# Where F reads the square from, and what frees a square's bank

**Profiler page.** How to read it: one execution, slowest core, us unless ns; L and a number is a source line. 1 busy time by engine, 2 the same in 40 slices (tenths; PEclk the granted TensorE clock), 3 DMA queues, 4 the chain that set the end, 5 groups by cost and what they waited for, 6 DMA issues and landing times.

```text
span 1186.7 us, 30593 instructions
## 1 busy us (share of the span) xinstructions
PE 1121.3 (94%) x11200; PEld 1004.1 (85%) x11200; DVE 825.6 (70%) x2368; ACT 727.2 (61%) x2193; POOL 289.8 (24%) x394
## 2 busy tenths in 40 slices
PE   4999999999999999999999999999999999999664
PEld 2998989889898988989898898989889898989443
DVE  2555577777777777777777777777777777767564
ACT  3656485674848567484856748485674848565423
POOL 2101231321313132131313213131321313130321
PEclk9999999999999999999999999999999999999776
DMA  3000000000000000000000000000000000000000
GB/s 146 8 4 9 1 12 1 14 1 12 1 2 9 0 12 0 11 1 2 9 0 12 0 11 1 2 9 0 12 0 11 1 4 3 0 9 1 6 3 3
DMA packets 14154, 10.14 MB, mean 9 GB/s; under 512 B 3616, under 2 KB 13856, under 8 KB 13984
## 3 DMA queue, kind: packets, MB, share of 16 engines
q1 hardware_dynamic: 14112, 9.57, 2.6%
HBM read 8.52 MB, written 1.05 MB: 8 GB/s over the span
## 4 chain that ended last, share of the span: by engine, by line
PE 76%; DVE 11%; ACT 5%; issue 5%; POOL 2%; DMA 0%; DVEq 0%; POOLq 0%; ACTq 0%; SPq 0%
PE core_bank L411 22%; PE core_bank L409 18%; PE layer_bank L421 6%; PE pre_bank L490 4%; ACT A L734 3%; PE layer_bank L663 2%; PE layer_bank L674 2%; DVE F L856 2%; PE layer_bank L574 2%; PE layer_bank L646 2%; PE layer_bank L580 2%; PE pre_bank L459 2%; PE pre_bank L421 1%; DVE moe L1114 1%; PE layer_bank L562 1%
## 5 line engine op out<-in xcount | busy, mean ns | idle before, releaser
L411 PEld LDWEIGHTS core_bank<-F,EE 128*128 128x128 f32 x2560 | 319.1, 191 | 52.4 <-DVE F L856 28.3
L411 PE MATMUL core_bank<-F,EE 128*128 128x128 f32 x2560 | 359.3, 279 | 3.6 <-DVE F L856 1.8
L409 PE MATMUL core_bank<-E_work 128*128 128x128 f32 x2048 | 279.7, 279 | 7.2 <-DVE F L856 7.0
L409 PEld LDWEIGHTS core_bank<-E_work 128*128 128x128 f32 x2048 | 250.2, 192 | 26.9 <-issue 18.9
L724 ACT ACTIVATE EE<-core_bank 128x512 f32<-128x512 f32 x320 | 187.5, 606 | 69.3 <-PE core_bank L409 67.8
L856 DVE SCALAR_TENSOR_TENSOR F<-E_work,core_bank 128x512 f32<-128x512 f32 x256 | 169.5, 678 | 22.6 <-ACT EE L724 22.3
L728 ACT ACTIVATE E_work<-core_bank 128x512 f32<-128x512 f32 x256 | 152.5, 605 | 42.7 <-PE core_bank L411 40.8
L1160 POOL TENSOR_TENSOR A<-A,rinv 128x512 f32<-128x512 f32 x64 | 66.5, 1040 | 210.7 <-DVE rinv L888 210.7
L734 ACT ACTIVATE P<-S,negmax 128x128 f32<-128x128 f32 x256 | 99.0, 390 | 15.0 <-DVE negmax L1082 15.0
L1140 POOL TENSOR_TENSOR rstd_q<-mv_q,const_eps 128x1 f32<-128x1 f32 x16 | 3.0, 189 | 334.6 <-DVE mv_q L864 334.6
L409 PE MATMUL core_bank<-E_first 128*128 128x128 f32 x512 | 72.0, 281 | 0.5
(11 more groups left out here) (206 smaller groups left out, 2132.6 us busy)
## 6 DMA issues: line engine op xcount, KB each, us to landing
packed<-weights_dram SPq DMA_DIRECT2D x1, 3577.0 KB, 13.5
x_pre<-x_dram SPq DMA_DIRECT2D x16, 64.0 KB, 1.7
ctx_pre<-ctx_dram SPq DMA_DIRECT2D x16, 64.0 KB, 1.7
x_post<-x_dram SPq DMA_DIRECT2D x16, 64.0 KB, 1.9
ctx_post<-ctx_dram SPq DMA_DIRECT2D x16, 64.0 KB, 1.8
out_dram<-x SPq DMA_DIRECT2D x16, 64.0 KB, 1.5
packed<-weights_dram SPq DMA_DIRECT2D x1, 387.0 KB, 3.5
mask_post<-mask_dram SPq DMA_DIRECT2D x16, 16.0 KB, 1.7
```

The costliest lines, as they stand in the source:

```text
L409: last = mm(out, src[:, hd, :], src[:, hd, :], start=True, stop=True)
L411: last = mm(out, EE[:, hd, :], F[:, hd, :], start=True, stop=True)
```

**Starting point.**

- time, median of 3 runs: 1190.33 us (1188.81 to 1190.39)
- time of the profiled execution: 1188.48 us
- its span: 1186.7 us
- mean granted TensorE clock: 0.979 of full speed
- TensorE matmul, busy: 1121.3 us (94%)
- TensorE weight load, busy: 1004.1 us (85%)
- DVE, busy: 825.6 us (70%)
- ACT, busy: 727.2 us (61%)
- GpSimd (POOL), busy: 289.8 us (24%)
- chain that ended last, share of the span: PE 76%, DVE 11%, ACT 5%, issue 5%, POOL 2%

**Computes.**

```python
def _iterative_inv(mat, n_iter=6):
    I = jnp.eye(mat.shape[-1], dtype=mat.dtype)
    K = mat
    scale = 1.0 / jnp.max(jnp.sum(K, axis=-2), axis=-1)[..., None, None]
    V = scale * jnp.swapaxes(K, -1, -2)
    for _ in range(n_iter):
        KV = K @ V
        V = 0.25 * V @ (13.0 * I - KV @ (15.0 * I - KV @ (7.0 * I - KV)))
    return V
...
X = kernel_1 @ _iterative_inv(kernel_2) @ (kernel_3 @ v)
```

**Change tried.** F takes the square from EE, ACT's copy in SBUF, instead of from the PSUM bank. So DVE no longer reads a square's bank, and TensorE may write the bank again when ACT has copied the square (`square_copied`), not when F is made (`F_ready`). DVE waited for `square_copied` before, too.

```diff
@@ core_bank_free
             k = next(k for k in range(slot - 1, slot - SLOTS, -1) if CORE_BANK_OF[k] == CORE_BANK_OF[slot])
             before_step, before_phase, before_g = core_place(2 * (k % SLOTS))
             n = STEPS * GROUPS * (c if k >= 0 else c - 1) + GROUPS * before_step + before_g + 1
-            return (F_ready if before_phase == 0 else E_copied), n
+            return (square_copied if before_phase == 0 else E_copied), n
@@ core, on the vector engine
                 dve.wait_ge(square_copied, n)
-                v.scalar_tensor_tensor(out=group(F, g), in0=group(src, g), scalar=3.0, in1=by(core_psum(step, 0, g)[:, :], P),
+                v.scalar_tensor_tensor(out=group(F, g), in0=group(src, g), scalar=3.0, in1=group(EE, g),
                                        op0=ALU.mult, op1=ALU.add).then_inc(F_ready, 1)
```

**Effect.** New time over old: 1.0073, so slower.

| | before | after |
|---|---|---|
| time, median | 1189.57 us | 1198.22 us (1197.32 to 1198.62) |
| ratio, 95% interval | | 1.0073 (1.0055 to 1.0090) |
| DVE, busy | 825.6 us | 876.8 us |
| GpSimd, busy | 289.8 us | 322.5 us |
| TensorE matmul, busy | 1121.3 us | 1122.3 us |

The changed kernel is 8.65 us slower. The page of after: its engines, and the chain of waits by engine and by line (shares of the span).

A forecast was written before the change was run, and what follows sets the result against it. TensorE was taken as the bound, with 76% of the chain that ended last. Three F's of 0.7 us times 16 elements gave 34 us at most; two thirds, 22 us, gave 1168 us, 8 in 10 between 1148 and 1186 us.

The forecast's parts named there:

- I take F's length as unchanged: F reading its second operand in SBUF was to keep its 0.68 us, as DVE's 128x512 reduction of S took 675 ns.
- Nothing is added: The same instructions were to run on each engine, with F only reading its second operand in SBUF instead of PSUM.
- two thirds of three F's on the chain in each iteration: TensorE's waits near 579.6, 585.0 and 630.3 us each end one F earlier: 34 us at most, 22 us counted on.
- ScalarE might end the wait next: Outside late copies, ScalarE or the norm's unchanged DVE and GpSimd steps end TensorE's wait next, so not all comes back.
- The way to slower: Both operands in SBUF, GpSimd's traffic slows F: 17 us more in all, kernel ends at about 1200 us; slower: 0.06.
- 1.04 us for each F on the chain: F slowed to the time of GpSimd's own 128x512 operations, 0.36 us more for each of three F's per iteration.

**Why the prediction was wrong.**

The prediction was 1168 us, 22 us faster; measured was 1198.22 us, 8.65 us slower than 1189.57.

The main cause: with the square taken from SBUF, F (3E plus the square, made by DVE) has both its inputs there, and then F and a GpSimd operation that reads SBUF shut each other out. F grew from 678 to 843 ns in the mean, with a median that stayed (680 and 681 ns) and single ones of 1543 ns. With the source changed and the bank still freed by F the kernel took 1232.87 us, 43 us more. With GpSimd's operations on SBUF turned into fills, which leave out what they compute, the same source cost 1 us (1168.53 against 1167.57 us).

Point by point:

- "I take F's length as unchanged" is the step that failed. It rested on a reduction of 675 ns that reads one tile in SBUF. That says how fast SBUF is read, and this was right, as the median shows. It says nothing of an instruction with two inputs there, and no row of such a one beside GpSimd was looked at.
- "Nothing is added" missed the other side. The exclusion lengthened GpSimd's operations too: the one-column operation of the next element's norm went from 190 to 564 ns, its power from 549 to 983 ns, and the masked keys of layer 0 from 1042 to 1423 ns. GpSimd's share of the chain of waits went from 2% to 9% of the span. With the square read in PSUM and the bank freed by F again in the first of the inverse's five steps alone, the kernel took 1191.19 us: 7.0 of the 8.65 us lay in this step, where F holds up the norm of the next element. The second step held the rest: with the first two put back it took 1188.32 us, the time of before.
- The earlier release of the bank was to bring two thirds of three F's on the chain in each iteration, of 34 us at most. Beside the long F's it gave 35 us (1232.87 to 1198.22 us); that this is near 34 is chance, as the F's that it took out of waits were up to 1.54 us long and not 0.7. Without the exclusion it gave nothing (1168.53 to 1168.06 us): TensorE was 0.72 us ahead at one place of the iteration, and then waited for act_g, the feed-forward's gate activations, which DVE makes behind ScalarE's exponentials; one group of these started 23.85 and 23.86 us into the iteration with the later and the earlier release. The prediction did say that ScalarE might end the wait next, but put a third on it, not all.
- The way to slower, F held up by GpSimd's traffic, was named, and its time, 1200 us, is near what came, in part by luck. Its sum is open: 1190 and 17 us make 1207, and how much of the release is left to reach 1200 was not worked out. It had only F's side of the wait and not GpSimd's, and its price, 1.04 us for each F on the chain, was too even: most F's kept 0.68 us, some took up to 1.54 us. What failed here is the chance given to slower, 0.06. The operation had changed from one SBUF input to two beside an engine that works a quarter of the time.

What stays open: the release could not be tried alone in the kernel with all of GpSimd's work, since as long as DVE reads the bank F must free it. The fills shorten GpSimd's 128x512 operations from 1.04 to 0.52 us and move waits, so the zero of the release is shown for that kernel. In the kernel with all of GpSimd's work only the sum of release and exclusion is measured, and for the last three steps it is nothing (1188.32 against 1189.34 us): the earlier bank spared the squares of the third step a wait of 0.39 us, and the longer F cost the products 0.24 us.

**What to carry to other kernels.**

Before an operand moves from PSUM to SBUF, count the SBUF inputs of the instruction: with the second one in SBUF DVE can block GpSimd and be blocked, and the price is paid on both engines. Look at the spread of one instruction's times (min, median, max), not only at its mean: a median that stays with a maximum that doubles points to a wait inside the instruction. And an F on the chain of waits is worth its length only as far as the next engine's schedule, here ScalarE's exponentials, lets TensorE run ahead.

**What the runs showed of the hardware.**

- A DVE instruction with two SBUF inputs beside a GpSimd operation: 1.54 us where that one reads SBUF and came first, 0.69 us where it only fills; with GpSimd's work turned into fills no F took more than 697 ns.
- Which one waits is decided by which came first: at 565.01 us F ran on in 0.69 us and the GpSimd operation of one column took 0.63 us; at 584.37 us F waited.
- The norm's DVE operation with a single SBUF tile as input, 128x128, was held up already before the change: 1010 ns in the mean beside GpSimd's reads, 460 ns with the fills in the kernel before (633 ns with them in the changed one). The same operation of the next element's norm went from 426 to 932 ns with the change, where GpSimd's later masked keys (568.78 us) ran into it (568.96 us). The Trainium skill, in SBUF — State Buffer, Who interferes with whom, counts `tensor_scalar` among the operations that can take the shared pair of ports in a 2-port mode; the 1010 against 460 ns agree with a wait for GpSimd; that such a mode was on is not shown here.
